# Experts that gather their own token rows, and a combination joined with the stage behind it

## The chip, the cores and the metric

The kernel runs on one core of a Trainium2 chip. The core has five engines with queues of their own: TensorE (PE, with its weight loads as PEld), VectorE (DVE), ScalarE (ACT), GpSimd (POOL) and SyncE (SP, which only issues transfers and waits). The metric is the device time of one execution in microseconds. Before the change three runs took 2950.19, 2955.98 and 2952.34 us, a median of 2952.34.

## The reference

Four layers follow one another on a state of 3125 nodes with 256 values each. Every layer reads the normalised state and adds its result to it.

```python
x = x + _L0_gnn_ref(_layernorm(x), edge_index, ...)      # attention over 53125 edges
x = x + _L0_ffn_ref(_layernorm(x)[None], ...)[0]         # 8 experts, each token to one
x = x + _L1_gnn_ref(_layernorm(x), ..., edge_type_8)     # relational layer, two passes over the edges
x = x + _L1_ffn_ref(_layernorm(x)[None], ...)[0]         # 8 experts, each token to two
```

In the first expert layer a token goes to the expert with the largest logit, if that one has not yet taken 489 tokens; the result of two dense layers (256 to 1024 to 256, relu) is scaled by the token's probability, with NaN and infinities replaced (0, 10000, -10000). In the second a token goes to its two best experts without a limit, each with a layer norm's scale and shift of its own and gelu, and the two results are added with weights.

## The kernel before

The nodes lie in 25 tiles of 128 (`NT` = 25, `NP` = 3200 rows). X is the state in SBUF, Y and Z are working buffers of the same size. The program is a row of stages; all engines meet between two stages. Products of full precision are made from a high and a low part of each operand, three matmuls for one.

`router_stage` (line 1715) exists for both expert layers. In the first it normalises X into Y, turns the tiles and makes the logits; in the second the logits come from the edge pass before it. VectorE then picks the experts, TensorE makes running sums with a triangular matrix, and VectorE works out for each token the slot that it has in its expert's list (`slot`, where its row is to be put, and `gslot`, where its result is found). Line 1798 is the only GpSimd instruction. In the first layer SyncE fills the rows of `slots_in` with zeros meanwhile; for the second layer the fill stands in `last_edge_pass` (lines 1343 to 1350), since slots without a token must hold defined values.

`experts_stage` (line 1897) begins with GpSimd's scatter of the token rows into `slots_in` (line 2007): 25 indirect transfers of 128 rows in the first layer, 50 in the second. SyncE waits for all of them before it loads the rows of block 0. Then come the blocks: 8 of 512 slots in the first layer, and in the second 17 to 24 of 384, of which the number used is known only on the chip. For each block SyncE loads the rows and the expert's weights W1 and W2 (1 MB each) into buffers of two parities, ScalarE and VectorE split the weights into high and low parts, TensorE turns the rows (line 2033) and makes the two layers' products (lines 2038 to 2040), and VectorE adds the bias (line 2168). GpSimd stores a block's result with one plain transfer (line 2001). The turning of block n+1's rows stands in TensorE's order behind the third column group of block n. The order of all instructions is fixed by the program; each engine runs its list in order and waits on semaphores.

`combine_stage` (line 2178) gathers each token's result with GpSimd (line 2198), 25 or 2 x 25 indirect transfers. VectorE scales it, replaces NaN and infinities in the first layer (lines 2215 to 2220) and adds it to X, five tiles at a time. In the second layer SyncE writes X out.

`rgcn_table_stage` (line 2243) follows the first combination. It loads the weights of 8 relations (2 MB), normalises all of X into Y, turns all tiles, and then makes for each tile four products of 512 columns (24 matmuls, line 2296), whose bias VectorE adds (line 2326), whose relu ScalarE takes (line 2344), and which SyncE stores as 1 MB of the table (line 2357). GpSimd makes the high part of a tile (line 2272). The two edge passes behind it gather rows of tables (lines 1081 and 1330).

## Time and profile before

| what | us |
|---|---|
| median of three runs | 2952.34 |
| the profiled execution's own time | 2951.6 |
| its span | 2949.8 |
| TensorE busy | 1696.9 (58%) |
| VectorE busy | 1461.2 (50%) |
| GpSimd busy | 1397.3 (47%) |
| ScalarE busy | 864.4 (29%) |

The span goes from the first to the last instruction. The busy share of an engine is a mean over stages with different limits, so the stages have to be looked at one by one: the page cuts the span into 40 slices of 73.7 us, and the timeline gives the instructions of a stretch in order, each with the idle time before it on its engine and what ended it. An indirect transfer is issued by GpSimd, and its row shows the issue, not the landing.

### The profile page before, as it was taken

What the parts mean: (1) busy time and instruction counts of PE and PEld (TensorE: products, weight loads), DVE (VectorE), ACT (ScalarE), POOL (GpSimd) and SP (SyncE); (2) the same over time, 40 slices, a digit from 0 to 9 for tenths busy, and PEclk for the clock granted to TensorE, in tenths of its full rate; (3) what the DMA queues carried; (4) which work ended last, traced back from release to release, by engine and by line L of the source; (5) the groups of instructions that cost most, each with busy time, mean ns of one, the idle gap of its engine ahead of it and who ended that gap; (6) DMA issues with size and microseconds to landing.
All of it is one profiled execution on the core that took longest, in us unless ns stands there. A gap on an engine that the chain in (4) does not pass through costs nothing. (4 is left out here: it accounts for less than half of the span.)

```text
span 2949.8 us, 34011 instructions
## 1 busy us (share of the span) xinstructions
PE 1696.9 (58%) x9380; PEld 1177.1 (40%) x9380; DVE 1461.2 (50%) x4242; ACT 864.4 (29%) x2088; POOL 1397.3 (47%) x1470
## 2 busy tenths in 40 slices
PE   3466666662469906955666666334444412999960
PEld 2233333331458805832333334011111112999960
DVE  4466666667446575533333333223332342777754
ACT  1233333332135503431111112101100111666640
POOL 0477777740110040047777774777777724000016
PEclk9655555555579957966778788555555556999985
DMA  3344444421344113554554554833333323444434
GB/s 107 98 111 110 110 111 110 111 66 47 122 138 140 55 53 102 198 171 120 161 157 153 161 154 148 309 105 106 106 105 106 106 77 125 161 163 163 156 102 122
DMA packets 239894, 370.47 MB, mean 126 GB/s; under 512 B 47820, under 2 KB 183938, under 8 KB 239417
## 3 DMA queue, kind: packets, MB, share of 16 engines
q0 software_dynamic: 70624, 197.10, 22.8%
q1 hardware_dynamic: 169064, 170.98, 17.6%
q8 instruction: 86, 1.41, 0.2%
q14 instruction: 120, 0.98, 0.1%
HBM read 266.89 MB, written 101.68 MB: 125 GB/s over the span
## 5 line engine op out<-in xcount | busy, mean ns | idle before, releaser
L712 POOL DMA_INDIRECT ga_ring<-h_table,srcI x416 | 406.7, 978 | 222.8 <-issue 222.8
L1330 POOL DMA_INDIRECT le_ring<-rel_table,relI x416 | 394.0, 947 | 156.8 <-issue 156.8
L1081 POOL DMA_INDIRECT ep_ring<-rel_table,relI x416 | 397.6, 956 | 144.8 <-issue 141.8
L1238 DVE TENSOR_TENSOR ACC<-ACC,ep_B 128x64 f32 x416 | 92.4, 222 | 343.5 <-PE ep_B L1185 290.2
L1548 DVE TENSOR_TENSOR ACC<-ACC,le_B 128x64 f32 x416 | 92.4, 222 | 334.5 <-PE le_B L1444 284.4
L1430 PE MATMUL le_A<-le_ring,le_hot 128*32 128x256 f32 x832 | 112.5, 634 | 232.9 <-DMA le_ring<-rel_table,relI 191.8
L1175 PE MATMUL ep_A<-ep_ring,ep_hot 128*32 128x256 f32 x832 | 88.4, 506 | 219.8 <-DMA ep_ring<-rel_table,relI 197.3
L2038 PE MATMUL ex_py<-ex_w_lo,ex_h_hi 128*128 128x256 f32 x736 | 210.2, 286 | 0.1
L2040 PE MATMUL ex_py<-ex_w_hi,ex_h_hi 128*128 128x256 f32 x736 | 207.9, 282 | 0.0
L2039 PE MATMUL ex_py<-ex_w_hi,ex_h_lo 128*128 128x256 f32 x736 | 207.8, 282 | 0.0
L2102 ACT ACTIVATE ex_hT<-ex_ph,ex_b1c 128x384 f32<-128x384 f32 (+1 forms) x224 | 137.1, 612 | 217.0 <-PE ex_ph L2040 215.0
L2157 DVE TENSOR_TENSOR ex_h_lo<-ex_hT,ex_h_hi 128x384 fp32r<-128x384 f32 (+1 forms) x224 | 133.4, 596 | 135.0 <-ACT ex_h_hi L2103 134.9
L2038 PE MATMUL ex_ph<-ex_x_lo,ex_w_hi 128*128 128x384 f32 (+1 forms) x448 | 162.1, 362 | 15.0 <-DVE ex_x_lo L2143 7.7
L1374 ACT ACTIVATE le_part<-le_A 128x256 f32<-128x256 f32 x104 | 39.8, 382 | 434.3 <-PE le_A L1430 434.3
L2039 PE MATMUL ex_ph<-ex_x_hi,ex_w_lo 128*128 128x384 f32 (+1 forms) x448 | 159.5, 356 | 0.0
L856 PE MATMUL ga_A<-ga_ring,ga_hot 128*32 128x264 f32 x832 | 115.3, 648 | 75.9 <-DVE ga_ring L945 73.0
L2040 PE MATMUL ex_ph<-ex_x_hi,ex_w_hi 128*128 128x384 f32 (+1 forms) x448 | 158.6, 354 | 0.0
L1127 ACT ACTIVATE ep_part<-ep_A 128x256 f32<-128x256 f32 x104 | 39.9, 384 | 402.2 <-PE ep_A L1175 402.2
L2001 POOL DMA_DIRECT2D slots_out<-Z x14 | 10.6, 754 | 281.2 <-DVE Z L2168 281.2
L2001 POOL DMA_DIRECT2D slots_out<-Y x14 | 10.7, 763 | 279.5 <-DVE Y L2168 279.5
L2039 PEld LDWEIGHTS ex_py<-ex_w_hi,ex_h_lo 128*128 128x128 f32 x736 | 139.9, 190 | 1.6
L2038 PEld LDWEIGHTS ex_py<-ex_w_lo,ex_h_hi 128*128 128x128 f32 x736 | 139.6, 190 | 2.0 <-DVE ex_h_lo L2157 0.3
(376 smaller groups left out, 4395.2 us busy)
## 6 DMA issues: line engine op xcount, KB each, us to landing
rel_table<-rg_rows SPq DMA_DIRECT2D x25, 1024.0 KB
rel_table<-Z SPq DMA_DIRECT2D x25, 1024.0 KB
Y<-in_L_ffn_W SPq DMA_DIRECT2D x22, 1024.0 KB
Z<-in_L_ffn_W SPq DMA_DIRECT2D x20, 1024.0 KB
slots_in<-zrow SPq DMA_DIRECT2D x6, 1536.0 KB
Z<-in_L_ffn_w SPq DMA_DIRECT2D x8, 1024.0 KB
Y<-in_L_ffn_w SPq DMA_DIRECT2D x8, 1024.0 KB
ga_ring<-h_table,srcI POOLq DMA_INDIRECT x416
```

The lines of the kernel that those rows point to most:

```text
L712: pool.indirect_dma_start(ring[:, k, :], None, g.Htab, bass.IndirectOffsetOnAxis(g.srcI[:, tile:tile + 1], axis=0)).then_inc(s_g[k // CK], 16)
L856: ins = nc.tensor.matmul(ps_A[k % 2][j * WIN:(j + 1) * WIN, 0:HROW], hot[:, s, t, :], ring[:, s * CK + t, :], start=True, stop=True)
L1081: pool.indirect_dma_start(ring[:, k, :], None, table, bass.IndirectOffsetOnAxis(g.relI[:, tile:tile + 1], axis=0)).then_inc(s_g[k // 4], 16)
L1238: dve.tensor_tensor(acc, acc, b[:, :, j * WIN:(j + 1) * WIN], ALU.add).then_inc(s_acc, 1)
L1330: pool.indirect_dma_start(ring[:, k, :], None, table, bass.IndirectOffsetOnAxis(g.relI[:, tile:tile + 1], axis=0)).then_inc(s_g[k // 4], 16)
L1430: ins = nc.tensor.matmul(ps_A[k % 2][j * WIN:(j + 1) * WIN, 0:D], hot[:, s, 4 * k + j, :], ring[:, s * CK + 4 * k + j, :], start=True, sto ...
L1548: dve.tensor_tensor(acc, acc, b[:, :, j * WIN:(j + 1) * WIN], ALU.add).then_inc(s_acc, 1)
L2038: nc.tensor.matmul(out, left[0], right[1], start=first, stop=False)
L2039: nc.tensor.matmul(out, left[1], right[0], start=False, stop=False)
L2040: return nc.tensor.matmul(out, left[0], right[0], start=False, stop=last)
L2102: nc.scalar.activation(hT[:, c % 2, :], ps_h[c % 2][:, 0:B], func, bias=bias).then_inc(s_act, 1)
L2157: dve.tensor_tensor(h_lo[:, c, :], hT[:, c % 2, :], h_hi[:, c, :], ALU.subtract).then_inc(s_hl, 1)
```

## The change

Four things are done.

1. The token rows are not scattered. The router's normalised rows are stored in order in `token_rows` (first layer: from the router; second: by groups of tiles during the last edge pass). Each block of the experts gathers its own rows from there with GpSimd, one indirect transfer for each 128 slots, by the table `take`; and it scatters its results with as many, by the table `put`, to `expert_rows`, where they lie in the order of the tokens. Slots without a token take row 0 and put their result in a row behind those that are read.
2. The tables `take` and `put` are made in the router with masks: for each tile of tokens a 128 x 128 mask of the slot's low part (times) a mask of its high part that carries the token's number, summed over the tiles by TensorE.
3. The zero fills of `slots_in` and `slots_out` go; the first router fills `expert_rows` (6400 rows) instead.
4. The last combination loads its rows with plain transfers and adds them with one VectorE instruction per tile and expert. The first combination becomes one stage with the table: groups of 2, 3, 5, 5, 5 and 5 tiles, the combination and layer norm of a group (`chain`) being put between the bias additions of the group before it.

```diff
 # last_edge_pass, sync
-            rows = g.XB[0:trash, :].rearrange("(r p) d -> p r d", p=P)
-            for r in range(0, trash // P, 12):
-                sp.dma_start(rows[:, r:r + 12, :], bcast(g.zrow[:], 1, 12)).then_inc(s_out, 16)
...
+            for q in range(NG):
+                sp.wait_ge(s_ln2, CUTS[q + 1])
+                sp.dma_start(g.tok[CUTS[q] * P:CUTS[q + 1] * P, :]..., g.Z[:, CUTS[q]:CUTS[q + 1], :]).then_inc(s_out, 16)
+            sp.wait_ge(s_out, 16 * NG)
 # router_stage, sync (first layer)
+                for r in range(0, 2 * NT, 10):
+                    sp.dma_start(rows[:, r:r + 10, :], bcast(g.zrow[:], 1, 10)).then_inc(s_z, 16)
+                for t in range(0, NT, 5):
+                    sp.wait_ge(s_ln, t + 5)
+                    sp.dma_start(g.tok[t * P:(t + 5) * P, :]..., g.Y[:, t:t + 5, :]).then_inc(s_st, 16)
 # router_stage, tensor
+            for u in range(KT):                               # KT = 25 or 50, NC = 32 or 72
+                pe.wait_ge(s_hot, u // 5 * 6 + u % 5 + 2)
+                ins = nc.tensor.matmul(ps_v[:, 0:NC], row_hot[:, u, :], col_hot[:, u, :], start=(u == 0), stop=(u == KT - 1))
 # router_stage, vector
+            step(dve.tensor_copy(place_i[:], place[:]))
+            step(dve.tensor_scalar(high_i[:], place_i[:], 7, None, ALU.arith_shift_right))
+            step(dve.tensor_copy(high[:], high_i[:]))
+            step(dve.scalar_tensor_tensor(lowp[:], high[:], -float(P), place[:], ALU.mult, ALU.add))
+            for v in range(0, KT, 5):
+                dve.tensor_tensor(row_hot[:, v:v + 5, :], bcast(g.iota[:], 1, 5), bcast(lowp[:, v:v + 5], 2, P), ALU.is_equal).then_inc(s_hot, 1)
+                for u in range(v, v + 5):
+                    dve.tensor_scalar(col_hot[:, u, :], g.iota[:, 0:NC], high[:, u:u + 1], name[:, u:u + 1], ALU.is_equal, ALU.mult).then_inc(s_hot, 1)
+            dve.wait_ge(s_inv, 1)
+            ...                                               # 7 small steps make put and take
 # experts_stage, gpsimd
-            for k in range(which + 1):
-                for t in range(NT):
-                    pool.indirect_dma_start(g.XB, bass.IndirectOffsetOnAxis(g.slot[:, k, t:t + 1], axis=0), tokens[:, t, :], None)...
+            def fetch(n):
+                pool.wait_ge(s_tr, n + 1)
+                for s in range(S):
+                    pool.indirect_dma_start(xb[n % 2][:, s, :], None, g.tok, bass.IndirectOffsetOnAxis(g.take[:, n * S + s:n * S + s + 1], axis=0))...
+            def store(n):
+                pool.wait_ge(s_py, n * S + 2 * S)
+                for s in range(S):
+                    pool.indirect_dma_start(g.res, bass.IndirectOffsetOnAxis(g.put[:, n * S + s:n * S + s + 1], axis=0), y[n % 2][:, s, :], None)...
+            fetch(0)
+            fetch(1)
+            for n in range(NB):                               # fetch(n + 2), then store(n)
 # combine_stage (second layer)
+                    for t in range(q * GT, (q + 1) * GT):
+                        dve.scalar_tensor_tensor(g.X[:, t, :], rows[k][:, t, :], g.wgt[:, k, t:t + 1], g.X[:, t, :], ALU.mult, ALU.add)...
 # combine_table_stage, tensor
+                for r in range(R2):
+                    if t > 0:
+                        pe.wait_ge(s_bias, (t - 1) * R2 + r + 1)
+                    ...                                       # 6 matmuls of 512 columns
+                    if r == 0 and t + 1 < NT:
+                        turn(t + 1)                           # waits for the normalised tile t + 1
 # combine_table_stage, vector
+            for q in range(NG):
+                for t in range(CUTS[q], CUTS[q + 1]):
+                    for slot in range(5):                     # four bias additions and the low part of tile t + 1
+                        ...
+                        while done < due(q, t - CUTS[q], slot):
+                            chain(q + 1, done)
+                            done += 1
```

`chain(q, k)` is the k-th of 19 + n instructions for a group of n tiles: three comparisons, an addition and a predicated copy for NaN and infinities, the addition to X, n statistics and 13 small ones. `due` spreads them so that all are done one tile before the group's end. The high part of a tile is now made by ScalarE, and so are the scaling of the results and the normalised tiles.

## Rows read from the trace of the kernel before

**Rows 1.** The page's slices: busy tenths of TensorE, and its granted clock.

```profile
PE   3466666662469906955666666334444412999960
PEclk9655555555579957966778788555555556999985
```

**Rows 2.** Stretches: length, busy us of PE, PEld, DVE, ACT, POOL, clock, DMA, GB/s.

```profile
760.00:780.00 20.00, 19.05 (x97) 18.96 (x96) 0.76 (x3) 6.67 (x15) 0.00 (x0) 0.50 0.00 1
...
1142.00:1284.00 142.00, 137.91 (x600) 113.73 (x600) 79.47 (x125) 63.17 (x100) 9.22 (x23) 0.98 0.54 180
...
1520.00:1525.00 5.00, 3.30 (x13) 2.04 (x14) 1.49 (x5) 0.90 (x2) 3.80 (x4) 0.66 0.37 106
...
1849.00:1882.00 33.00, 10.55 (x60) 2.99 (x60) 6.68 (x25) 2.30 (x6) 25.04 (x26) 0.50 1.07 383
...
2482.00:2860.00 378.00, 360.66 (x2526) 353.36 (x2526) 276.13 (x506) 249.56 (x480) 15.12 (x20) 0.98 0.44 154
```

**Rows 3.** Timeline, end of the first router to the first product: start, us, engine, line.

```profile
791.74 0.18 DVE L1894 TENSOR_SCALAR rt_rtok<-rt_rtok 128x25 f32<-128x25 f32 x1
...
799.63 0.22 ACT L2079 ACTIVATE ex_b1c<-ex_ph 128x64 f32<-128x64 f32 x1 [17.24 <-PE ex_ph L2018]
...
805.99 2.50 DVE L2148 TENSOR_TENSOR ex_w_lo<-Z,ex_w_hi 128x512 fp32r<-128x512 f32 x4 [14.07 <-ACT ex_w_hi L2088]
...
824.92 0.97 POOL L2007 DMA_INDIRECT slots_in<-Y,slot  x1 [0.30 <-issue]
...
833.46 1.29 DVE L2128 COPY ex_xT<-ex_px 128x512 f32<-128x512 f32 x2 [24.97 <-PE ex_px L2033]
...
837.32 0.80 PE L2038 MATMUL ex_ph<-ex_x_lo,ex_w_hi 128*128 128x512 f32 x1 [3.91 <-DVE ex_x_lo L2143]
```

**Rows 4.** Timeline, the same points of the second expert layer.

```profile
2411.98 0.18 DVE L1894 TENSOR_SCALAR rt_rtok<-rt_rtok 128x25 f32<-128x25 f32 x1
...
2427.27 2.50 DVE L2148 TENSOR_TENSOR ex_w_lo<-Y,ex_w_hi 128x512 fp32r<-128x512 f32 x4 [6.55 <-ACT ex_w_hi L2088]
...
2487.93 0.69 PE L2038 MATMUL ex_ph<-ex_x_lo,ex_w_hi 128*128 128x384 f32 x1 [3.78 <-DVE ex_x_lo L2143]
```

**Rows 5.** Timeline: two fp32 products of the first router, masks of an edge pass.

```profile
775.63 3.42 PE L1773 MATMUL rt_l<-rt_gw,rt_xT 128*128 128x8 f32 x16
...
783.57 0.88 PE L1778 MATMUL rt_q<-rt_both,ones 128*128 128x200 f32 x2
...
1293.59 1.29 DVE L1206 TENSOR_TENSOR ep_hot<-dstrel,iota 128x512 f32<-128x512 f32 x2 [12.44 <-ACT ACC L1116]
```

**Rows 6.** Timeline, first combination and the front of the table stage.

```profile
1038.14 1.05 DVE L2205 MEMSET cb_low<- 128x256 f32 x3 [8.02 <-PEq L101]
...
1051.50 0.83 DVE L2217 TENSOR_SCALAR cb_bad<-Z 128x1280 int32<-128x1280 f32 x1
...
1056.45 1.49 DVE L2221 TENSOR_TENSOR X<-X,Z 128x1280 f32<-128x1280 f32 x1
...
1064.00 2.16 POOL L2198 DMA_INDIRECT Z<-slots_out,gslot  x1 [0.30 <-issue]
...
1113.18 3.71 ACT L2334 ACTIVATE rg_w_hi<-rg_w 128x2048 fp32r<-128x2048 f32 x2 [87.59 <-DMA rg_b<-in_L_gnn_b]
...
1115.19 4.50 DVE L2308 TENSOR_TENSOR rg_w_lo<-rg_w,rg_w_hi 128x2048 fp32r<-128x2048 f32 x2 [12.29 <-ACT rg_w_hi L2334]
```

**Rows 7.** The table's products by tile: ns min/median/max, first and last start.

```profile
L2296 PE MATMUL rg_p<-rg_w_hi,rg_x_lo x200: 387/389/647, 1142.5 to 1279.6; 128*128 128x512 f32 x100
```

**Rows 8.** The page's groups: busy us, mean ns, idle before and releaser.

```profile
L1330 POOL DMA_INDIRECT le_ring<-rel_table,relI x416 | 394.0, 947 | 156.8 <-issue 156.8
...
L2001 POOL DMA_DIRECT2D slots_out<-Z x14 | 10.6, 754 | 281.2 <-DVE Z L2168 281.2
```

**Rows 9.** Timeline, first gather of the last combination.

```profile
2867.21 1.03 POOL L2198 DMA_INDIRECT Z<-slots_out,gslot  x1 [10.75 <-PEq L2184]
```

**Rows 10.** DMA issues: count, KB each, median us to landing.

```profile
x_saved<-X SPq DMA_DIRECT2D x1, 3200.0 KB, 12.9
```

More of the change, by code:

```diff
@@ L1913, in experts_stage @@
         w1, w2, xb, y = [], [], [], []
-        tokens, spare = (g.Y, g.Z) if which == 0 else (g.Z, g.Y)
-        for free in (spare, tokens):
+        for free in (g.Y, g.Z):
             flat = free[:].rearrange("p t d -> p (t d)")
@@ L1943, in experts_stage @@
         s_py = g.sem(pre + "py")
[L1944 to L1945 removed]
+        s_turn = g.sem(pre + "turn")
         block = ctx.enter_context(nc.Block())
@@ L2183, in combine_stage @@
     assert NG * GT == NT
-    with ExitStack() as ctx:
-        sb = lambda n, s, d=F32: ctx.enter_context(nc.sbuf_tensor(pre + n, s, d))
-        bad = sb("bad", [P, GT, D], I32)
-        low = sb("low", [P, 3, D])
-        s_g = [g.sem(f"{pre}gather{k}") for k in range(NG)]
-        s_dve = g.sem(pre + "dve"); s_out = g.sem(pre + "out"); s_x = g.sem(pre + "x")
-        block = ctx.enter_context(nc.Block())
-        rows = (g.Z, g.Y)
-        filled = g.YB[0:NE * B0 if which == 0 else NB1 * B1, :]
-        @block.gpsimd
-        def _(pool):
-            for t in range(NT):
-                for k in range(which + 1):
-                    pool.indirect_dma_start(rows[k][:, t, :], None, filled, bass.IndirectOffsetOnAxis(g.gslot[:, k, t:t + 1], axis=0)).then_inc(s_g[t // GT], 16)
+    rows = (g.Z, g.Y)
@@ new lines, in combine_stage, with _ @@
+    s_g = [g.sem(f"cb_loaded{q}") for q in range(NG)]
+    s_first = g.sem("cb_first_added"); s_x = g.sem("cb_second_added"); s_out = g.sem("cb_out")
+    with nc.Block() as block:
+        @block.sync
+        def _(sp):
+            for q in range(NG):
+                for k in range(2):
+                    a = k * NP + q * GT * P
+                    sp.dma_start(rows[k][:, q * GT:(q + 1) * GT, :], g.res[a:a + GT * P, :].rearrange("(t p) d -> p t d", p=P)).then_inc(s_g[q], 16)
+            for q in range(NG):
+                sp.wait_ge(s_x, q * GT + GT)
+                full = GT if q < NG - 1 else GT - 1
+                sp.dma_start(g.out[q * GT * P:(q * GT + full) * P, :].rearrange("(t p) d -> p t d", p=P), g.X[:, q * GT:q * GT + full, :]).then_inc(s_out, 16)
+            sp.dma_start(g.out[(NT - 1) * P:N, :], g.X[0:LAST, NT - 1, :]).then_inc(s_out, 16)
+            sp.wait_ge(s_out, 16 * (NG + 1))
```

396 lines of the change are left out of this document (235 added, 161 removed).

## The prediction

> **What bounds the kernel now.** I read the page's slices first. TensorE's row [rows 1] shows three kinds of stage: two full ones at 9 (the experts of either layer, slices 12-13 and 34-37), long ones at 4 to 6, and slices at 0, 1 or 2: slice 14 (combination of the first layer), slices 32-33 (router and scatter of the second) and 38-39 (last combination). In those a stage waits for something that is not arithmetic, and they are where the change works.
>
> The table by stretches comes next [rows 2]. The experts of the second layer are TensorE's: 360.66 us busy of 378 at clock 0.98. The table stage (1142 to 1284) is TensorE's too, 137.91 of 142, with VectorE at 79.47 and ScalarE at 63.17. The edge pass of the second layer is GpSimd's own issue time: 416 gathers of 947 ns with 156.8 us of issue gaps, waiting for nothing else [rows 8]. Then the timeline at the two starts of the experts [rows 3, 4]: between the last instruction of the router and the first product lie 45.4 us (791.92 to 837.32) and 75.8 us (2412.16 to 2487.93). They are filled by GpSimd's scatters, 25 and 50, one each 1.27 us (0.97 busy, 0.30 between), while weights lie split since 808.49 and 2429.77. Last, the combinations [rows 6, 7, 9]: the first one and the front of the table stage take from 1038.14 to 1142.5, when the first table product starts; the last one goes from 2867.21 to the end of the span, 75 gathers one behind the other.
>
> All durations are from the profiled execution: 2951.6 us with a span of 2949.8. The sum is made against 2951.6; the median of the runs, 2952.3, lies 0.7 above.
>
> **The change, part by part.**
>
> *1. The scatters go, and each block of the experts gathers its rows.* First layer: SyncE, TensorE and ScalarE set up as before; the turn semaphore that the first gather waits for comes behind ScalarE's copy at 799.63 [rows 3], 7.9 us after the router's end. Four gathers of 1.27 us and about 2 us of landing (estimate) give 15 us; the turning of four tiles takes about 2 more. VectorE is in program order: it first splits W1 (2.50 us, ends 808.49, so 16.6 us after the router), then makes the two copies and the low part of the rows, which took 3.86 us from 833.46 to the first product. Both paths meet at 17 us, so the first product stands at 20.6 instead of 45.4: **24.8 us gained**. Second layer: W1's low part ends at 2429.77, 17.6 us after the router; with the same 3.9 us (three tiles instead of four, so a bound) the product stands at 21.5 instead of 75.8: **54.3 gained** [rows 4]. What is late next is the split of W1, that is the landing of its load.
>
> In the run of blocks GpSimd now issues 8 indirect transfers per block of the first layer and 6 of the second, where it issued one direct one (14, and 14 from the other buffer, so 28 blocks: 8 and 20 [rows 8]). A second-layer block lasts 18.4 us (about 368 us from 2487.93 on over 20 blocks), a first-layer one 24 (191 us from 837.32 on over 8). Six times 1.27 is 7.6 us, eight times 10.2. Queued on GpSimd are only other fetches and stores. The fetch of block n+1 is issued as block n-1 starts and is needed a quarter into block n, one block of slack. The cover is TensorE's work, so I cost this at nothing.
>
> GpSimd's issues can stretch: in the first combination, while VectorE compares and copies by mask, one took 2.16 us instead of 0.97 [rows 6]. Even at 2.46 us each, six are 14.8 and eight 19.7, still inside a block.
> The Trainium skill (DMA: Bandwidth & Descriptors, section SWDGE vs HWDGE vs iDMA) speaks against moving row loads here: GpSimd writes the descriptor rings in SBUF, and VectorE locks it out in its 2-port modes, while transfers issued by SyncE are immune. The trace agrees with the stretch (2.16 against 0.97); by the worst row the sum stays as it is.
>
> *2. The tables are made with masks.* Small VectorE steps are about 0.22 us apart, 0.18 of it busy [rows 3]. Four are dropped in each layer (two casts or their like, the row counter), 2 added for the names, 4 for the place, 7 behind TensorE: net 9, 2 us. The masks: a comparison of 128x512 costs 1.29 us for two [rows 5], so 640 columns about 0.74; five narrow ones at about 0.14 make 1.4 us per group, 7 us for 5 groups and 14 for 10. TensorE needs 25 and 50 fp32 products, each of two records in this trace: 16 records with 8 columns took 3.42 us, 0.21 each; with 200 columns 0.41 [rows 5]. With 32 and 72 columns I take 0.23, so 0.46 per product, near the first because 72 is nearer to 8. That is 11.5 and 23 us, more than VectorE's masks, so TensorE bounds. The clock there: 0.50 in 760 to 780 though TensorE was busy 19.05 of 20 us [rows 2], so I take half speed. With about 1.5 us of first group and latency: **15 and 26.5 us lost**. Ends: VectorE's bound (7 and 14, so 13 us less in all) and 0.82 per product (27 us more in all).
>
> *3. Zero fills.* The first router fills 6.55 MB instead of 4.2 and stores 3.3 MB of tokens. At the 383 GB/s of the old fill [rows 2] this is 26 us, beside more than 30 us of router behind it (760 to 791.92 alone [rows 2, 3]): nothing; uncovered, the 5.6 MB more would cost 15 us. The fill in the second edge pass (12 MB) goes, but that pass is bound by GpSimd's issues [rows 8], so nothing is gained; the ring of 48 tiles would cover a store's 3 to 6 us. At that pass's end SyncE waits for the store of the last two tiles: **1.4 us lost** (ends 0 and 3).
>
> *4. First combination and table in one stage.* Before: from 1038.14 to the first product at 1142.5, 104.4 us [rows 6, 7]. After: loading two tiles and 2.25 MB of weights, 10 to 11 us (the 3200 KB copy took 12.9 [rows 10]); the weights' high part 3.71 and low part half of 4.50 behind it; ahead of them on ScalarE the scaling of five tiles, a table load and two normalisations that wait for VectorE's first chain, about 8. The first product comes at 24.3 us: **80 gained** (ends 74 and 86).
> The products then run slower. Per tile TensorE takes 5.5 us now (137.91 over 25); the transposes, 2 per tile, come into its stream: 5.7. VectorE needs 3.18 per tile (79.47/25) and now a chain of 24 instructions per group of five: three comparisons of 1280 at 0.83, two additions at 1.49, a predicated copy of about the same, five statistics at 0.4, thirteen small at 0.22: 12 us. TensorE's order matters: the transpose of tile t+1 stands behind the first product of tile t, and a group's normalised tiles come only when its whole chain is done. Group 1 (8 us of chain) must fit beside one tile, group 2 (12 us) beside two tiles, groups 3 to 5 beside four each. Waits: about 5.6 us, then 7, then 2 to 3 three times. After a wait of 2.7 us in the first edge pass the clock was granted at 0.66 over the next stretch [rows 2], so the two long waits and perhaps the others cost some 2 us each again. 25 x 5.7 = 142.5, waits 21, clock 6: 170 instead of 138, **32 lost** (ends 5, if the chain hides, and 57). Net gain 48.
>
> *5. Last combination.* From 2867.21 [rows 9] to 2949.8 are 82.6 us. After: 6.55 MB in by ten SyncE loads and 3.2 MB out. At the 254 GB/s of the 3200 KB copy (12.9 us [rows 10]) 9.75 MB take 38.4 us, plus 2 of landing; VectorE's 50 instructions at 0.4 are 20 us beside it. **42 gained** (ends 35 and 52, the latter at 383 GB/s [rows 2]).
> By the Trainium skill (DMA: Bandwidth & Descriptors, section Bandwidth, measured) a load of 1 MB moves at 341 GB/s; by that, an estimate, this stage would take 31 us and the sum be 9 us lower. No row here shows such loads alone.
>
> *6. The experts' tails.* The last block's store is 4 or 3 issues instead of one: 3 to 4 us more of issue, some of it given back by smaller landings: **4 us lost in both** (ends 0 and 8).
>
> Sum: 24.8 + 54.3 + 48 + 42 = 169.1; less 15 + 26.5 + 1.4 + 4 = 46.9: 122 us. 2951.6 - 122 = **2830**.
>
> **Rivals.**
> *A, the new chains cost more than I took:* masks at the price of 200 columns (+27) and table stage at its worse end (+20): 2877. For it: both are series of small dependent steps. Against: the nearer rows.
> *B, the table stage loses the fast clock:* with a wait in each group the products would go at 1.2 GHz, 0.43 us instead of 0.23 each, 24 per tile: 25 x 4.8 = 120, of which 20 is already in my sum as waits and re-warming. 2930. For it: 0.66 in the stretch with a wait. Against: 0.98 in the stage before, and waits that lie 20 us apart.
> *C, slower: GpSimd bounds the experts.* If its issues stretch beside VectorE, the blocks wait for rows. 120 issues in the second and 64 in the first layer against 368 + 191 us of blocks: the gain of 122 is eaten when one costs 3.7 us. At 4 us: 736 - 559 = 177 lost, so 3007. Against: the longest here is 2.16, beside heavier VectorE work.
> The lock in the Trainium skill (SBUF — State Buffer, section Who interferes with whom) is exclusive, so this is how such a stretch would come; no run here shows it at that length.
> *D, better:* the masks run at full clock or at VectorE's bound (-13) and the chains hide better (-18): 2799.
>
> **How the numbers follow.** Forecast 0.60, A 0.20, B 0.05, C 0.03, D 0.12. Range 2795 to 2882: it takes in D and A and leaves out B and C. 0.2% (6 us) is about what a measurement of this kernel can tell from no change. Faster: 0.96; within: 0.01; slower: 0.03.
>
> **What would show it.** First product 20 to 22 us behind the router's end in both layers, with VectorE's split of W1 ahead; in the router a run of 50 and 100 fp32 records at about 0.23 us; GpSimd idle between blocks; a table stage of about 195 us in all, TensorE waiting for normalised tiles in the first five tiles; a last stage near 40 us. Wrong if TensorE waits for rows inside the blocks, or if the table stage shows a clock near 0.5.

## The result and the profile after

The changed kernel takes 2826.21 us (median of four runs, 2825.86 to 2827.48) against 2952.32 for the kernel before, measured beside it: a ratio of 0.9572, 95% interval 0.9556 to 0.9589. The forecast was 2830. The profiled execution has a span of 2824.3 us, 125.5 less than before, against a forecast of 122.

Three rows of the slices of the page after (each slice 70.6 us now):

```profile
PE   2466666665349947954666666433444444899993
POOL 0477777770013310037777777477777750233331
PEclk9755555555559978976877787655555555899997
```

Against [rows 1]: the slices at 0 to 2 of TensorE between the first experts and the table, and ahead of the second experts, are gone, and only the last slice stays low. GpSimd stands at 1 to 3 inside the experts (slices 11 to 14 and 34 to 39, counted from 0 as in the prediction), so it is far from full there.

The whole span splits at instructions that both traces have. All lengths are differences of start times, before and after; the last column is the forecast's term.

| stretch | before | after | gained | forecast |
|---|---|---|---|---|
| ahead of the first router | 736.06 | 735.55 | 0.5 | 0 |
| first router | 55.9 | 69.8 | -14.0 | -15 |
| router's end to the first product | 45.4 | 26.0 | 19.4 | 24.8 |
| blocks, first layer | 191.4 | 191.7 | -0.3 | 0 |
| last results to the next stage | 9.4 | 15.0 | -5.5 | -2 |
| combination and table, to the edge pass's first gather | 250.4 | 199.7 | 50.7 | 48 |
| two edge passes, to the second router's products | 1111.6 | 1112.9 | -1.3 | -1.4 |
| second router from there | 12.0 | 37.1 | -25.1 | -26.5 |
| router's end to the first product | 75.8 | 25.2 | 50.6 | 54.3 |
| blocks, second layer | 366.1 | 365.9 | 0.2 | 0 |
| last results to the next stage | 13.2 | 12.5 | 0.7 | -2 |
| last combination | 82.6 | 33.0 | 49.5 | 42 |

The masks of the first router, from the timeline (start us, duration, engine, line, what; in brackets the idle time before it and what ended it):

```profile
791.87 0.82 DVE L1915 TENSOR_TENSOR rt_row_hot<-iota,rt_lowp 128x640 f32<-128x640 f32 x1
792.61 1.12 DVE L1917 TENSOR_SCALAR rt_col_hot<-iota,rt_high,rt_name 128x32 f32<-128x32 f32 x5
792.96 10.88 PE L1793 MATMUL rt_v<-rt_col_hot,rt_row_hot 128*128 128x32 f32 x50 [9.02 <-DVE rt_col_hot L1917]
...
803.87 0.19 DVE L1920 COPY rt_held<-rt_v 128x32 f32<-128x32 f32 x1 [3.07 <-PE rt_v L1793]
```

TensorE works through its 50 records of 0.217 us without a gap and VectorE waits 3.07 us for it at the end: TensorE bounds, as forecast, at 0.43 us per product instead of the 0.46 taken from [rows 5]. Narrow masks follow one another at 0.20 us and not 0.14 (five in 1.03), so five groups take VectorE 8.8 us and not 7. The second router shows 100 records in 21.6 us.

The start of the experts, first layer; it answers to [rows 3]:

```profile
812.82 0.37 SPq L2004 DMA_DIRECT2D Y<-in_L_ffn_w  x1
813.56 0.95 POOL L2023 DMA_INDIRECT Y<-token_rows,take  x1 [77.61 <-PEq L2065]
817.32 0.95 POOL L2023 DMA_INDIRECT Y<-token_rows,take  x1 [0.30 <-issue]
818.40 2.54 DVE L2187 TENSOR_TENSOR ex_w_lo<-Y,ex_w_hi 128x512 fp32r<-128x512 f32 x4 [13.01 <-ACT ex_w_hi L2127]
825.51 1.97 PE L2072 MATMUL ex_px<-ident,Y 128*128 128x128 f32 x8 [13.44 <-DMA Y<-token_rows,take]
831.39 0.80 PE L2077 MATMUL ex_ph<-ex_x_lo,ex_w_hi 128*128 128x512 f32 x1 [3.90 <-DVE ex_x_lo L2182]
```
```profile
812.00:826.00 14.00, 0.56 (x4) 0.49 (x4) 2.54 (x4) 3.04 (x6) 9.07 (x10) 0.50 0.86 264
```

(The second fence is the table by stretches: length, busy us of PE, PEld, DVE, ACT and POOL, granted clock, DMA share, GB/s.) The router ends at 805.39. The first gather comes 8.2 us behind it and the fourth is issued at 817.32, both as forecast; W1 is split at 820.94, 15.6 us behind the router. But TensorE gets the rows only at 825.51, 8.2 us after the start of the last gather's issue and 7.2 after its end, where I had put 2. From there to the first product it takes 5.9 us as forecast. The second layer shows the same: last issue over at 2400.8, rows at 2407.54.

The tail of the first layer's experts:

```profile
1025.25 0.97 POOL L2030 DMA_INDIRECT expert_rows<-Z,put  x1 [17.68 <-DVE Z L2207]
1029.07 0.97 POOL L2030 DMA_INDIRECT expert_rows<-Z,put  x1 [0.30 <-issue]
1038.02 0.37 SPq L2305 DMA_DIRECT2D Z<-expert_rows  x1
```

```profile
1031.00:1038.00 7.00, 0.00 (x0) 0.00 (x0) 0.00 (x0) 0.00 (x0) 0.00 (x0) 0.50 0.00 0
```

Four issues instead of one, and the next stage begins 8 us after the end of the last, though by the stretch in the second fence no engine and no transfer does anything from 1031 on.

The joined stage, TensorE's waits, and three stretches of the same table:

```profile
1063.45 0.76 PE L2382 MATMUL ct_p<-ct_w_hi,ct_x_lo 128*128 128x512 f32 x1 [6.56 <-DVE ct_x_lo L2454]
1079.85 0.69 PE L2370 MATMUL ct_t<-ident,Y 128*128 128x128 f32 x2 [5.88 <-ACT Y L2335]
1099.57 0.67 PE L2382 MATMUL ct_p<-ct_w_hi,ct_x_lo 128*128 128x512 f32 x1 [2.35 <-DVE ct_x_lo L2454]
1104.88 0.69 PE L2370 MATMUL ct_t<-ident,Y 128*128 128x128 f32 x2 [2.51 <-ACT Y L2335]
1137.06 0.44 PE L2370 MATMUL ct_t<-ident,Y 128*128 128x128 f32 x2 [1.06 <-ACT Y L2335]
```
```profile
1066.00:1090.00 24.00, 17.83 (x68) 13.85 (x67) 16.40 (x37) 9.95 (x21) 0.00 (x0) 0.87 0.21 73
1090.00:1110.00 20.00, 15.13 (x52) 11.27 (x51) 15.22 (x34) 10.65 (x22) 0.00 (x0) 0.74 0.36 123
1110.00:1140.00 30.00, 28.94 (x132) 23.44 (x131) 24.58 (x49) 17.88 (x36) 0.00 (x0) 1.00 0.50 170
```

The first product stands 25.4 us behind the stage's start (forecast 24.3, before 104.4). Products take 166.1 us instead of 137.9. TensorE waits at all five borders between groups, 5.88, 2.51, 1.06, 1.07 and 1.09 us, and 2.6 us more for the low parts. At 1110 to 1140 a group of five takes 29.8 us with one wait of 1.06, so a tile is 5.75; 25 of them are 143.8, the waits 14.2, and 8.1 us are left for the half clock at the front and behind the long waits.

The last combination:

```profile
2791.26 0.37 SPq L2232 DMA_DIRECT2D Z<-expert_rows  x1
2797.55 2.07 DVE L2249 SCALAR_TENSOR_TENSOR X<-Z,wgt,X 128x256 f32<-128x256 f32 x5 [17.66 <-DMA Y<-expert_rows]
```
```profile
2791.00:2806.00 15.00, 0.00 (x0) 0.00 (x0) 8.45 (x22) 0.00 (x0) 0.00 (x0) 0.50 0.96 304
2805.00:2824.00 19.00, 0.00 (x0) 0.00 (x0) 12.43 (x32) 0.00 (x0) 0.00 (x0) 0.50 0.87 292
```

VectorE never waits between 2797.55 and 2817.42, and the DMA engines are busy at 0.96 and 0.87. So both look like the bound; an experiment below tells them apart.

### The profile page after: what moved, and what is told of

Read it like the earlier page. It is cut to its first block and busy times, and to the rows that moved or that the text cites. A ratio compares the mean times of both kernels' runs of the same rounds, so it can differ in the third digit from the quotient of the medians.

```text
span 2824.3 us, 33798 instructions
## 1 busy us (share of the span) xinstructions
PE 1733.6 (61%) x9530; PEld 1209.5 (43%) x9530; DVE 1458.4 (52%) x4414; ACT 885.7 (31%) x2143; POOL 1406.9 (50%) x1458
## 5 line engine op out<-in xcount | busy, mean ns | idle before, releaser
L856 PE MATMUL ga_A<-ga_ring,ga_hot 128*32 128x264 f32 x832 | 115.3, 647 | 75.8 <-DVE ga_ring L945 73.2
L2030 POOL DMA_INDIRECT expert_rows<-Y,put x46 | 50.6, 1099 | 190.1 <-DVE Y L2207 180.3
L2079 PEld LDWEIGHTS ex_py<-ex_w_hi,ex_h_hi 128*128 128x128 f32 x736 | 139.9, 190 | 0.0
```

The source lines that it names most:

```text
L856: ins = nc.tensor.matmul(ps_A[k % 2][j * WIN:(j + 1) * WIN, 0:HROW], hot[:, s, t, :], ring[:, s * CK + t, :], start=True, stop=True)
L2079: return nc.tensor.matmul(out, left[0], right[0], start=False, stop=last)
```

## The experiments

The ratios to the kernel before have intervals of about 0.0015 either way (4 to 5 us), and stretches that no edit touches differ by up to 4 us between executions: the two edge passes took 1109.1 to 1113.1 us, and where the joined stage was not edited its products took 163.6 to 166.7. So effects of a few us are read from the length of the stretch concerned, and the time is given beside it.

### Rows beside fewer weights

```diff
             def load(n, i, par, last):
                 e = expert(sp, n)
+                if isinstance(n, int) and n == 1:
+                    sp.wait_ge(s_xb[0], 16 * S)
                 sp.wait_ge(s_w1l, n * NG + NG)
```

> Edit: in both expert stages SyncE issues the two 1 MB weight loads of block 1 only when block 0's gathered rows have landed. Theory T (contention): the last row gather of block 0 landed 7.2 us after its issue (first layer, 817.32 +0.95 to 825.51) and 6.8 us (second, 2399.84 to 2407.54) because about 4 MB of weights and the rows of two blocks share the DMA engines at 0.86 busy. Then with 2 MB of weights in flight instead of 4 the turning of the rows starts 2 to 4 us earlier in each layer, the first product 22 to 24 us behind the router instead of 26.0 and 25.2, and the kernel takes 2820 to 2823. Rival R (the landing is the indirect gather's own latency behind GpSimd's issues): the first product stays within 0.5 us of where it is and the time at 2826. The end of the experts is the same or is later only if block 1's weights become late (TensorE waits at its first product, 24 and 18 us later; they need about 8 us to land, so no).

The second run has the wait at n == 0, between W1's load and W2's.

> Edit: as the run before, but already the load of block 0's second weight matrix waits for block 0's rows, so only 1 MB of weights stands beside the gathers. Theory T: the rows land in 2 to 3.5 us, before W1's low part is ready; the first product is then bound by VectorE in program order (W1's low part 2.54 us, then two copies and the low part of the rows, 3.9 us) and comes about 21 us behind the router in both layers; W2 is issued near 821 and lands near 826, needed by ScalarE 0 to 2 us before its first use, so of 9 us in both layers 6 to 9 show: 2817 to 2820. Rival R (own latency): nothing moves, 2826. A third way: ScalarE waits for W2 in program order ahead of the first activation, and what the start gives is lost there, 2822 to 2826.

From the router's end to the first product, first and second layer: 26.0 and 25.2 us in the changed kernel, 24.4 and 23.4 with 2 MB of weights held back, 22.4 and 21.9 with 3 MB. Times 2820.87 (0.9549) and 2818.63 (0.9538). The rows of the second run:

```profile
818.78 0.94 POOL L2025 DMA_INDIRECT Y<-token_rows,take  x1 [0.30 <-issue]
823.11 1.57 PEld L2074 LDWEIGHTS ex_px<-ident,Y 128*128 128x128 f32 x8 [9.76 <-DMA Y<-token_rows,take]
...
2406.13 0.63 ACT L2138 ACTIVATE ex_w_hi<-Y 128x512 fp32r<-128x512 f32 x1 [8.77 <-DMA Y<-in_L_ffn_W]
2409.26 0.41 PE L2079 MATMUL ex_ph<-ex_x_lo,ex_w_hi 128*128 128x384 f32 x1 [2.04 <-ACT ex_h_hi L2144]
```

The landing behind the end of the last issue falls from 7.2 us to 5.8 and 3.4 in the first layer, and from 6.8 to 5.4 and 3.1 in the second. The runs below that hold nothing back show 6.7 to 8.1, and those that hold back W2 as well 3.2 to 3.4. The more is held back, the earlier the rows: contention is shown. Beside 1 MB of weights 3.4 us stay, where the prediction had 2. The third way came true in part, in the second layer: W2 lands at 2406.13, and TensorE waits 2.04 us for ScalarE where it waited 0.69 (2417.76 in the changed kernel). From the first product to the last combination it took 381.2 us instead of 378.4, so most of the 3.3 us won there were lost again. The longer wait for ScalarE is 1.4 us of the 2.8. Both runs that hold back W2 in this layer took 381.1 to 381.2 us here, all the others with blocks as in the changed kernel 376.5 to 380.2, so the loss is shown, but its size only roughly. In the first layer nothing was lost (206.3 against 206.6).

### Mask products in one pass

```diff
-        col_hot = sb("col_hot", [P, KT, NC]); row_hot = sb("row_hot", [P, KT, P])
+        col_hot = sb("col_hot", [P, KT, NC], F32R if which == 0 else F32); row_hot = ...
```

> Edit: in the first router alone the masks are written as fp32r, so each mask product is one record of TensorE instead of two. Theory T (TensorE bounds the masks): its 50 records of 0.217 us end 3.1 us after VectorE's last mask (800.79 to 803.87); with one record per product VectorE's 1.77 us per group of five bounds, the copy of the result comes at about 801.2 to 801.6 and the router ends 2.3 to 2.7 us earlier: about 2823.7. Rival R (what follows the last mask is latency between the engines, or fp32r costs as much per record as two): less than 1 us, 2825.5.

```profile
799.82 1.25 PE L1793 MATMUL rt_v<-rt_col_hot,rt_row_hot 128*128 128x32 f32 x5 [0.52 <-DVE rt_col_hot L1917]
801.11 0.19 DVE L1920 COPY rt_held<-rt_v 128x32 f32<-128x32 f32 x1 [0.52 <-PE rt_v L1793]
```

TensorE now waits for VectorE in each group (0.52) and VectorE for TensorE only 0.52 us at the end instead of 3.07. From the first mask to the copy are 9.44 us instead of 12.00: 2.6 won, inside what theory T gave. TensorE's two records per product were the bound. The time was 2820.40 (0.9550), 3 us more than that below; in the profiled run the two edge passes, untouched by the edit, were 3.8 us shorter.

### The turning one product later

```diff
-                    if r == 0 and t + 1 < NT:
+                    if r == 1 and t + 1 < NT:
                         turn(t + 1)
```
(and ScalarE's and VectorE's split of the turned tile moved with it)

> Edit: in the joined stage the transposes of tile t+1, ScalarE's and VectorE's split of it, stand behind the second product of tile t instead of the first. TensorE waited for normalised tiles 5.88, 2.51, 1.06, 1.07 and 1.09 us at the five borders of groups. Theory T (the last three waits are the order of the work: ScalarE normalises right behind the last Relu of the tile before, and TensorE asks one product too early): a product of 1.4 us more of room takes the waits of 1.06 to 1.09 to zero and shortens the first two by about 1.4 each; 5 to 6 us in all, 2820 to 2821. Rival R (the split of tile t+1 is then late for its first product, which takes the wait over): waits of TensorE for ct_x_lo appear at 25 tiles, each 0.2 to 0.5 us, and the time stays or gets 3 to 8 us worse, 2826 to 2834.

TensorE's waits in the stage, in sum, number and longest, the changed kernel first (the 6.56 us ahead of the first product are among them), then this one:

```profile
PE ct_t L2370 <- ACT Y L2335: 11.6, 5, 5.9
PE ct_p L2382 <- DVE ct_x_lo L2454: 9.2, 3, 6.6
```
```profile
PE ct_p L2382 <- DVE ct_x_lo L2454: 17.6, 10, 6.6
PE ct_t L2370 <- ACT Y L2335: 1.4, 1, 1.4
```

The waits for normalised tiles went from 11.6 us to 1.4, as theory T said, and waits for the low parts rose from 9.2 to 17.6, as rival R said, though in 10 places and not 25. The products took 165.6 us instead of 166.1, the kernel 2826.61. A wait was exchanged, nothing was won: each tile's split now stands behind a piece of the chain or behind ScalarE's five normalisations.

### A shorter chain, other groups

Without the five instructions that replace NaN and infinities (this input has none):

> Edit: the joined stage leaves out the replacement of values that are not finite (three comparisons, an addition and a copy by mask in each group's chain); with the inputs at hand the result is the same. VectorE has then 14 + n links per group instead of 19 + n, and 6.0 us less of chain for a group of five (3 x 0.82, 1.48, 1.69), 3.5 us less for three. Theory T (the first two waits, 5.88 and 2.51 us, are the chain that does not fit beside two and three tiles; the last three, about 1.07 each, are ScalarE's place for the normalisation and not the chain): the first goes to 2 to 3 us, the second to 0 to 1, the last three stay at 1.0 to 1.1, the clock comes back sooner; the first product also comes 1.5 us earlier (group 0's chain stands before w_lo only if that chain is late, so 0 to 1.5); products 158 to 162 us instead of 166.1, the kernel 2819 to 2823. Rival R (all five are ScalarE's order): the waits stay, only the clock's and the fetch's times remain; 2825 to 2827. Other rival: VectorE's load as a whole sets the pace, then all five waits shrink in the same proportion (122.8 us busy to 92).

With other groups:

```diff
-    CUTS = (0, 2, 5, 10, 15, 20, NT)
+    CUTS = (0, 3, 7, 11, 15, 20, NT)
```

> Edit: the groups of tiles of the joined stage are (3, 4, 4, 4, 5, 5) instead of (2, 3, 5, 5, 5, 5). Each group's chain must fit beside the tiles of the group before it, less one: that was 1 tile for the chain of three (about 8.7 us with its gaps; wait 5.88) and 2 tiles for the chain of five (11.8 us; wait 2.51). Now it is 2 tiles (11.5 us) for a chain of four (about 10.3 us) and then 3 tiles for four each time. Theory T (a wait is the chain less its cover): the waits of the first two borders fall to the 1.0 to 1.1 of the others, so 5.9 us less, and TensorE's clock, granted at 0.74 to 0.87 up to 1110 now, comes back sooner and gives 2 to 5 us; against that stands about 0.5 to 1 us at the front, since group 0 has three tiles. Products 157 to 160 us instead of 166.1, kernel 2817 to 2820. Rival R (VectorE's load early in the stage, and not the cover, makes the waits): they only move to later borders, 163 to 167 us, 2824 to 2828.

First the shorter chain, then the groups:

```profile
1078.70 0.69 PE L2370 MATMUL ct_t<-ident,Y 128*128 128x128 f32 x2 [4.34 <-ACT Y L2335]
1100.08 0.44 PE L2370 MATMUL ct_t<-ident,Y 128*128 128x128 f32 x2 [1.58 <-ACT Y L2335]
1129.41 0.44 PE L2370 MATMUL ct_t<-ident,Y 128*128 128x128 f32 x2 [0.58 <-ACT Y L2335]
```
```profile
1083.76 0.44 PE L2370 MATMUL ct_t<-ident,Y 128*128 128x128 f32 x2 [3.27 <-ACT Y L2335]
1109.63 0.65 PE L2370 MATMUL ct_t<-ident,Y 128*128 128x128 f32 x2 [2.61 <-ACT Y L2335]
...
1166.21 0.44 PE L2370 MATMUL ct_t<-ident,Y 128*128 128x128 f32 x2 [2.82 <-ACT Y L2335]
1196.04 0.44 PE L2370 MATMUL ct_t<-ident,Y 128*128 128x128 f32 x2 [1.10 <-ACT Y L2335]
```

The shorter chain made the products 156.7 us, 9.5 less (2815.64 us in a single run), better than forecast; all waits behind the first product fell from 14.2 to 7.7 us, and the other 2.9 us are the clock (0.96 on the mean over the products instead of 0.94), for a tile without a wait takes 5.75 us as before. But the first wait fell only to 4.34, and the last three did move, to 0.58. So the waits are neither the length of the chain alone nor ScalarE's order alone. The groups refute the idea of "chain less cover": a chain of four beside three tiles waits 2.6 us, and one of five beside three tiles 2.8. Five borders (the third is left out above, 2.62) now cost 12.4 us instead of 11.6, the products 164.6 instead of 166.1, and the front 1.1 us more (first product 26.5 us behind the start): 2825.84 us, no change. The rival's prices (163 to 167, 2824 to 2828) were right.

### The zero fill put back

```diff
+            rows = g.old.rearrange("(r p) d -> p r d", p=P)
...
+            for r in range(0, NB1 * B1 // P, 12):
+                sp.dma_start(rows[:, r:r + 12, :], bcast(g.zrow[:], 1, 12)).then_inc(s_old, 16)
...
```

> Edit: the zero fill that the change took out of the second edge pass is put back (9 MB to a tensor of its own, nothing reads it), beside the same 416 row gathers of GpSimd. Theory T (that pass is bound by GpSimd's issue of the gathers, 947 ns and gaps, and its ring of 48 tiles covers 3 to 6 us of a store burst): the pass from its first gather to the router's prefix products is 557.4 us as now, within 1 us, and the kernel 2826, within 2. Rival R (the fill slows the gathers that feed the ring): 10 to 25 us more, 9 MB at about 380 GB/s being 24 us of the DMA engines, 2836 to 2851.

The pass took 556.5 us against 557.4, the kernel 2825.54 (0.9569): no effect. This puts back the 9.4 MB for `slots_in`; the 2.8 MB for `slots_out` that the kernel before also filled here stay out. So the removal of the 9.4 MB was worth nothing, as forecast; the rest was not tested.

### One addition instead of two

```diff
-                for k, done in ((0, s_first), (1, s_x)):
+                for k, done in ((0, s_x),):
```

> Edit: the last combination loads both experts' rows as now but adds only the first expert's (25 VectorE instructions instead of 50; the output lacks the second expert's part). Now the stage takes 33.0 us: 6.3 us to the first instruction, 50 instructions of 0.40 us back to back, 6.4 us of last store. Theory T (VectorE bounds once the first rows are there): its run of 19.9 us shrinks until the loads bound it; the loads are 6.55 MB, at 304 GB/s 21.5 us, so the last group starts near 2812 instead of 2815 by the present times, and the stage takes 29 to 31 us. Rival R (the DMA engines bound all of it: 9.83 MB at 0.96 and 0.87 busy): the stage stays at 32 to 33 us, VectorE only waits between the groups. Second rival (VectorE alone, the loads are far ahead): 23 to 24 us.

```profile
2800.00 2.07 DVE L2249 SCALAR_TENSOR_TENSOR X<-Z,wgt,X 128x256 f32<-128x256 f32 x5 [17.61 <-DMA Y<-expert_rows]
2803.90 2.07 DVE L2249 SCALAR_TENSOR_TENSOR X<-Z,wgt,X 128x256 f32<-128x256 f32 x5 [1.84 <-DMA Y<-expert_rows]
```

In one run (2827.69 us, without the second expert's part in the output) VectorE has half the work and waits 1.6 to 1.8 us for each later group of rows (the groups begin at 2800.00, 2803.90, 2807.68, 2811.44 and 2815.13); the stage takes 32.2 us (2793.66 to 2825.9) instead of 33.0. The loads bound: a group of 1.31 MB every 3.8 us, 345 GB/s. VectorE's 3.97 us per group in the changed kernel is a hair slower, so there the two lie on top of each other, and taking away half of VectorE's work gives only 0.8 us. Rival R was right.
The Trainium skill (DMA: Bandwidth & Descriptors, section Bandwidth) states 341 GB/s for a load of 1 MB issued from GpSimd. This run's loads, of 0.65 MB each and issued by SyncE one behind the other, come near it with 345, and the estimate of 31 us that the prediction worked out from the page lay nearer to the 33.0 than my 40.6.

### More issues on GpSimd

```diff
                 for s in range(S):
+                    for to in (g.dump if n >= 2 else ()):
+                        pool.indirect_dma_start(to, IndirectOffsetOnAxis(put ...), g.zrow[:], None).then_inc(s_dump, 16)
                     pool.indirect_dma_start(xb[n % 2] ...
...
```

> Edit: ahead of each row gather of the experts' blocks 2 and up GpSimd issues four more indirect scatters of 128 zero rows to tensors that nothing reads: 24 issues per block of the first layer instead of 8, 18 instead of 6 in the second... plus the stores, so 16 + 4 + 4 = 24 and 12 + 3 + 3 = 18. Theory T (an issue costs 0.97 us + 0.30 also here, and now 7.6 of 18.4 and 10.2 of 24 us per block are used, so GpSimd has more than half of its time free): 18 issues are 22.9 us for a block of 18.4 and 24 are 30.5 for 24, so GpSimd becomes the bound: (22.9 - 18.4) x 18 + (30.5 - 24) x 6 = 81 + 39 = 120 us more, less some blocks of lead: 2920 to 2950. Rival C (issues stretch beside VectorE's work, 2.2 us or more each): over 3100. Rival D (the DMA engines or VectorE's lock hide it: more issues cost nothing): 2830.

> Edit: as the run with four more issues ahead of each row gather, with two: 12 issues of GpSimd per block of the second layer and 16 of the first, instead of 6 and 8. With four an issue cost about 1.38 us (1.08 busy and 0.30 between) where it was the bound, 18 of them 24.8 us against a measured 25.0 per block. Theory T (issues are free up to TensorE's time of the block): 12 x 1.38 = 16.6 of 18.4 us and 16 x 1.38 = 22.1 of 24, so the kernel stays at 2826 to 2832 and POOL's idle time shrinks. Rival R (part of the extra issues shows in any case, by DMA traffic or VectorE's lock): half of what four cost, 2890 to 2920.

With four: 3011.18 us in a single run, 185 more. In the second layer, from the first product to the last results' first store, 499.9 us for 20 blocks, 25.0 each; 18 issues at 1.39. The first layer became 47 us longer, the second 132, against 39 and 81 expected. The form of the bound is right, its price was too low, since an issue here is 1.08 us and not 0.97:

```profile
L2024 POOL DMA_INDIRECT dump<-zrow,put x324 | 348.9, 1077 | 109.0 <-issue 100.3 <-PE ex_px L2075 8.7
```

It is not the density that makes it dearer. In the blocks of the changed kernel, where GpSimd is mostly idle, the mean was already 1.05 to 1.10, and the edge passes, dense as well, have 0.95 to 0.98. 0.97 was the price at the front of the experts, and what adds the 0.1 inside the blocks was not tested.

With two: 2867.47 us in a single run, 41 more, where theory T said 0 to 6 and its rival 64 to 94. TensorE waited for rows in the second layer 9 times, and GpSimd itself waited (last row, over 200 us of this layer, 2505 to 2705):

```profile
PE ex_px L2075 <- DMA Z<-token_rows,take: 19.0, 8, 3.1
...
PE ex_px L2075 <- DMA Y<-token_rows,take: 1.3, 1, 1.3
...
POOL expert_rows L2032 <- DVE Y L2210: 27.1, 5, 6.3
```

These are 20.3 of about 33 us there (8 are in the first layer, half of them behind its last results). GpSimd's mean load is 16.6 of 18.4 us, and it was not full: in every second block of most of the layer it waits 4.5 to 6.3 us for VectorE's results, because the store of a block stands in its order ahead of the next fetch, which then starts late. Single issues of up to 3.73 us come on top; what each of the two costs was not separated. The changed kernel, at 8.3 of 18.4, has no such wait: the slack that I costed at nothing is real, but it ends below full load.

The other 13 us of the second layer are TensorE's clock. From the first product to the last results, the changed kernel first:

```profile
2412.86:2778.80 365.94, 359.39 (x2520) 352.29 (x2520) 271.62 (x497) 249.81 (x480) 123.35 (x112) 0.99 0.45 151
2418.87:2818.06 399.19, 372.37 (x2520) 362.55 (x2520) 271.73 (x498) 249.52 (x480) 259.33 (x226) 0.96 0.52 176
```

The same 2520 records are busy 13.0 us longer at a mean granted clock of 0.96 instead of 0.99, and behind seven of the nine waits the granted clock falls to 0.50 for some us. A wait of TensorE thus cost about 1.6 times its own length here.

### Versions made from these

The first takes the held loads of the second run, the groups (3, 4, 4, 4, 5, 5), and masks in fp32r in both routers, the name masks of five tiles in two wide instructions (names of second choices negative).

> Edit: three together. (1) The load of block 0's second weights and all of block 1's behind block 0's rows (alone it made 3.6 and 3.3 us less from the router's end to the first product). (2) Masks in fp32r in both routers (names of second choices negative, so that 12 bits hold them), and the name masks of five tiles in two wide VectorE instructions instead of five narrow ones. (3) Groups (3, 4, 4, 4, 5, 5) in the joined stage. Expected by theory: a group of masks costs VectorE 0.82 + about 0.25 + 0.25 in the first router (1.77 now) and 0.82 + 0.42 + 0.45 in the second (1.87 now); five and ten groups then take 6.6 and 17 us where TensorE took 11.9 and 22.5: 5 us less each. Start of the experts 6.9 us less, joined stage 6 to 9 less. Together 23 to 26: 2800 to 2804, faster than both kernels. Rival (the parts overlap or VectorE's wide in-place product is as dear as the five narrow ones): 2808 to 2814.

The second has the old groups again, holds back only block 1's loads in the second layer, and deals the chain out earlier (`room`) with ScalarE's normalisation two products earlier:

```diff
+            room = 5 * (n - 1) - (2 if n > 2 else 0)
-            while done < len(sizes) and sum(sizes[:done]) * 5 * (n - 1) < ...
+            while done < len(sizes) and sum(sizes[:done]) * room < ...
...
+                        if q + 1 < NG and CUTS[q + 1] - CUTS[q] > 2 and t == CUTS[q + 1] - 2 and r == 1:
+                            normal(q + 1)
...
-                    if q + 1 < NG and t == CUTS[q + 1] - 2:
+                    if q + 1 < NG and CUTS[q + 1] - CUTS[q] == 2 and t == CUTS[q + 1] - 2:
                         normal(q + 1)
```

> Edit, against the combined run before: the groups of tiles are (2, 3, 5, 5, 5, 5) again (with 3, 4, 4, 4 the waits only moved and the products took no less); a group's chain is dealt out two places earlier, so that it ends behind the third place of the tile before the group's last, and ScalarE normalises the next group behind the second Relu of that tile instead of the fourth; and in the second layer only the loads of block 1 wait for block 0's rows, not W2 of block 0, which had made TensorE wait 2.0 us at 2409 instead of 0.7. Theory T (the waits of 1.06 to 1.09 us are ScalarE's order: the normalisation stands behind the last Relu, which ends 1.5 us behind the products of its tile, and TensorE asks 1.4 us later for the turned rows): they go to zero, the third border (2.51, with 2.35 for x_lo behind it) shrinks by 1 to 3 us, the first stays; 4 to 7 us less in the joined stage, 2800 to 2805 in all. Rival R (VectorE's backlog before the border makes them: the links dealt out tighter delay VectorE's bias additions and x_lo): waits for ct_x_lo or for ct_rows appear in their place, and the joined stage is the same within 1 us; 2805 to 2809.

The first came to 2809.58 us (0.9516, interval 0.9503 to 0.9529), the second to 2803.31 (0.9493, 0.9480 to 0.9506), 23 us below the changed kernel. The first missed the 2800 to 2804 expected of it, since its joined stage gave nothing; the second lies in its theory's range. The masks gave what was expected: 8.5 us from the first mask to the tables instead of 13.5, and 19.7 instead of 24.5. With the groups the joined stage took 201.8 us. The same groups alone had taken 199.2, and stages without any edit 196.9 to 200.1, so what the groups cost is not shown; they came out again. In the second version the products took 164.3 us, 1.9 less, which by itself lies within what unedited stages show. The waits tell more:

```profile
1069.12 0.69 PE L2383 MATMUL ct_t<-ident,Y 128*128 128x128 f32 x2 [5.90 <-ACT Y L2346]
1092.49 0.79 PE L2395 MATMUL ct_p<-ct_w_hi,ct_x_lo 128*128 128x512 f32 x1 [2.95 <-DVE ct_x_lo L2467]
1111.86 0.50 PE L2395 MATMUL ct_p<-ct_w_hi,ct_x_lo 128*128 128x512 f32 x1 [0.45 <-DVE ct_x_lo L2467]
```

Four of the five waits for normalised tiles are gone. At the last three borders 0.45 us for the low part stand in the place of each 1.07, at the second 1.31 and 2.95 in the place of 2.35 and 2.51. All waits behind the first product are 11.8 us; they were 14.2 in the changed kernel and 14.2 to 15.5 in the other runs with this stage unedited. So of each wait of 1.07 about 0.6 us went by the two edits together, which no run separates, and the rest moved to VectorE. Theory T had the last three borders go to zero, and 0.45 stayed at each; at the second the wait was only exchanged. The first border stays as it was; what would shorten it was not found. Of the 20.8 us by which this version's span is shorter, the two routers give 9.6, the two starts of the experts 5.8 and the joined stage 2.7; the rest lies in stretches that no edit touched.

## Why the prediction came out as it did

The time lay 3.8 us below the forecast. What the change removes and what it adds was named rightly, but one path was wrong (item 1) and several terms were mis-sized: the starts of the experts by 9 us and the tails by 1 against the forecast, the last combination by 7.5, the joined stage by 2.7 and the masks by 2.4 in its favour. That the sum is so near is luck.

1. *Start of the experts.* Gains of 19.4 and 50.6 us, not 24.8 and 54.3. The failing step was "about 2 us of landing": it was 7.2, because four weight loads were in flight. So the first product came 26.0 and 25.2 us behind the router's end, not the 20 to 22 named as a sign. The path by VectorE's split of W1 was nearly right (done 15.6 us behind the router, forecast 16.6); "what is late next is the split of W1" was not, it was the rows. Where the rows had less beside them, the product came 1.6 to 3.6 us earlier.
2. *Masks.* -14.0 and -25.1 us against -15 and -26.5. TensorE bounds at half clock as forecast, 0.43 us per product. VectorE's narrow masks were under-sized (0.14, measured 0.20), which changed nothing until TensorE's bound was taken away.
3. *Fills.* Nothing, by the run that put most of one back; both edge passes -1.3 against -1.4.
4. *Joined stage.* 50.7 against 48. Front 79.0 against 80. Products 28.2 lost against 32: my waits of 21 us were 14.2: the first border was right (5.9 for 5.6), the second waited 2.5 us, and 2.35 for a low part ahead of it, instead of 7, and the later ones 1.07 instead of 2 to 3. The clock and what else is left cost 8 and not 6. That a group's wait is what is left of its chain beside the tiles was my reasoning, and the run with other groups refuted it.
5. *Last combination.* 49.5 against 42, the largest miss of one stage. I had sized 9.75 MB at the 254 GB/s of one copy of 3.2 MB in 12.9 us [rows 10], where the ends of a single transfer count fully; ten loads one behind the other ran at 345.
6. *Tails.* -5.5 and +0.7, together -4.8 against -4; the even split was wrong. In the first layer four issues end 7.0 us behind the start of the last results where one ended 2.7 us behind it; against that the rows of the last issue are small and have landed by 1031, while the plain store moved data until 1034. The quiet up to the next stage is 7 us now and was 4 before, and in the second layer it is the other way round (6 and 9). I cannot say why; the tails' sum came near to mine only because these two cancel. In the second layer three smaller stores landed sooner than the plain one.
7. *Rivals.* A (dearer chains) and B (half clock): neither came; the clock was back at 1.00 from 1110 on. D (VectorE's bound in the masks, chains that hide better) held in its second half, with 4 us instead of 18. C (GpSimd bounds): issues took 1.05 to 1.10 us on the mean, far from the 3.7 us from which C decides. But the slack ends sooner than that figure says: with twice the issues the kernel lost 41 us, as GpSimd's order, the waits of its stores for VectorE, and TensorE's clock behind each late row count too, and C's sum has none of them.

## What to carry to other kernels

When scattered rows are replaced by gathers inside the blocks, the issues hid under TensorE while their queue was about half loaded, and no longer at nine tenths, and the first gathers should not share the DMA engines with loads that are needed later. Size a stage of many large transfers by a stream of them, not by one transfer from issue to landing. In the joined stage, moving the turning alone won nothing: look who takes the place next on each engine before such an edit. And see how far a stretch that no edit touches differs between executions before a gain of a few us is read from one.

## What the runs showed of the hardware

- The last of four indirect gathers of 128 rows of 1 KB lands 7.2 us behind the end of its issue beside 4 MB of weight loads (DMA share 0.86), 3.4 us beside 1 MB.
- Indirect issues take 0.97 us in the front of the experts and 1.05 to 1.10 on the mean inside their blocks, whether GpSimd is mostly idle or packed, with 0.30 between; single ones took up to 3.73.
- TensorE's waits for rows, 20.3 us in nine pieces, cost another 13.0 us through the granted clock (0.96 instead of 0.99 on the mean).
- Between the first experts, which end in GpSimd's stores, and the next stage lie 7 us in which no engine works and the DMA engines move nothing (1031 to 1038). What fills them was not tested.
- A product of 128 x 128 with 32 columns in fp32 is two records of 0.217 us at a clock of 0.50; in fp32r one of 0.25, and the kernel's result stayed right with whole numbers up to 3200 in it.
- Five VectorE instructions on 32 columns with two operands from pointers take 1.03 us; two on 160 columns do the same in 0.47 (the versions made from these).
